# Unread matmuls in the first and the last tile, and three weight splits moved into the first tile, in a two-layer cross-attention kernel

## The diff under test

`keep_busy(bank, n)` issues n matmuls of 128x128 by 128x512 f16 into a bank that is free at that point; nobody reads them, and the next real matmul overwrites the bank. They are put ahead of one key group (8 matmuls of 128x128 f32) and of the first query (20) in the head, ahead of each of tile 0's 32 maxima (1 each), of the first scores of tiles 0 and 1 (16 and 26), and all through B of the last tile (4 ahead of each of the four transposes, 6 ahead of the query, 5 and then 15 times 1 ahead of the maxima, 12 and then 9 times 1 ahead of the scores, 14 ahead of the projection). The splits of Wo, w1 and w2 move from behind tile 0's maxima to three places between them, on ACT and on DVE, and PE waits for `v1r` instead of `w23` ahead of its first step.

```diff
@@ -105,7 +105,7 @@
 
 
 PRE_ACT = Steps(nums("ch{}", C) + by_chunks("wk") + nums("sq{}", B + 1) + ["small_k"] + by_chunks("wq") + ["kh0", "kh1", "kh2", "small_v"]
-                + by_chunks("wv") + ["kh3", "small_q", "small_o", "k1h0", "k1h1"] + nums("ve{}", B) + by_chunks("wo", "w1", "w2"))
+                + by_chunks("wv") + ["kh3", "small_q", "small_o", "k1h0", "k1h1"] + by_chunks("wo") + ["ve0", "ve1"] + by_chunks("w1") + ["ve2"] + by_chunks("w2") + ["ve3"])
 PRE_POOL = Steps(nums("cl{}", C) + ["r", "ve"])
 PRE_PE = Steps("k0 rb k1 k2 k3 kk".split() + nums("v{}", B) + ["vr", "vv", "vvr"])
 
@@ -117,7 +117,7 @@
 PRE_DVE = Steps(["inv", "cnt", "cntv", "cntm", "cntr", "mc", "mg"] + by_chunks("wk") + ["ms", "mr0", "mr", "pw", "sc", "scr", "rm", "small_k", "ct"]
                 + key_steps(0) + ["kl0"] + key_steps(1) + ["wq0", "wq1", "kl1"] + key_steps(2) + ["wq2", "wq3", "kl2"] + key_steps(3)
                 + ["small_v", "kl3", "k1l0", "k1l1", "e", "er"] + by_chunks("wv") + ["small_q", "small_o"]
-                + ["vr", "v1", "v1r0", "v1r"] + by_chunks("wo", "w1", "w2"))
+                + by_chunks("wo", "w1", "w2") + ["vr", "v1", "v1r0", "v1r"])
 
 
 PE_F = Steps(["xb"] + order_qm() + ["mt"])
@@ -940,18 +940,19 @@
             act.wait_ge(pre_dve, PRE_DVE.upto(0, "kl3"))
             q_hi(0, 0)
             q_hi(0, 1)
+            weight_hi("wo")
             value_rows(0)
             value_rows(1)
+            weight_hi("w1")
             q_hi(0, 2)
             value_rows(2)
+            weight_hi("w2")
             q_hi(0, 3)
             value_rows(3)
             store_values()
             neg_max(0)
             store_values1()
             store_keys1()
-            for n in ("wo", "w1", "w2"):
-                weight_hi(n)
             act.wait_ge(late_in, 48)
             act.wait_ge(keys_out, 16)
             act.wait_ge(keys_rest_out, 16)
@@ -1387,6 +1388,7 @@
             small_lo("small_o")
             q_lo(0, 0)
             q_lo(0, 1)
+            weight_lo("wo")
             maxima(0, 0)
             maxima(0, 1)
             maxima(0, 2)
@@ -1395,6 +1397,7 @@
             maxima(0, 5)
             maxima(0, 6)
             maxima(0, 7)
+            weight_lo("w1")
             q_lo(0, 2)
             maxima(0, 8)
             maxima(0, 9)
@@ -1404,6 +1407,7 @@
             maxima(0, 13)
             maxima(0, 14)
             maxima(0, 15)
+            weight_lo("w2")
             q_lo(0, 3)
             maxima(0, 16)
             maxima(0, 17)
@@ -1423,8 +1427,6 @@
             maxima(0, 29)
             maxima(0, 30)
             maxima(0, 31)
-            for n in ("wo", "w1", "w2"):
-                weight_lo(n)
             dve.wait_ge(late_in, 48)
             dve.wait_ge(values1_out, 16 * (B + 1))
             step(1, 0, None)
@@ -1452,6 +1454,10 @@
                     ins = split_chunk(dst, lhs, rhs, c, chunks)
                 return ins
 
+
+            def keep_busy(bank, n):
+                for _ in range(n):
+                    pe.matmul(bank[:, :], WQ[:, 0, 0, 0:P], WQ[:, 1, 0, :], start=True, stop=True)
 
             def act_done(name):
                 pe.wait_ge(pre_act, PRE_ACT.upto(0, name))
@@ -1530,6 +1536,8 @@
             def max_unit(f, n):
                 m, s, half = n // 8, n % 8 // 2, n % 2
                 bank = free_f(f, f"m{n}")
+                if static_first(f):
+                    keep_busy(bank, 1)
                 if n % 8 == 0:
                     pe.wait_ge(act_f, ACT_F.upto(f, f"qh{m}"))
                 if n == 0:
@@ -1546,11 +1554,13 @@
 
             def scores_rest(a, q):
 
+                bank = free_a(a, f"r{q}")
+                if q == 0 and early(a):
+                    keep_busy(bank, (16, 26)[a])
                 if q == 0:
                     pe.wait_ge(stack0_in, N_STACK * (a + 1))
                     pe.wait_ge(max0_in, 16 * a + 16)
                     pe.wait_ge(keys0_in, N_KEYS0 * batch_of(a) + N_KEYS0)
-                bank = free_a(a, f"r{q}")
                 for g in range(G0):
                     ins = pe.matmul(bank[32 * g:32 * g + 32, :], Kst[0:97, 4 * g + q, REST:SK],
                                     Qst[0:97, 4 * g + q, :], start=True, stop=True)
@@ -1603,6 +1613,8 @@
 
             def x2_transpose(b_, s):
                 bank = free_b(b_, f"x2t{s}")
+                if static_last(b_):
+                    keep_busy(bank, 4)
                 pe.wait_ge(dve_b, DVE_B.upto(b_, f"x2_{s}"))
                 for c in range(C):
                     ins = pe.transpose(bank[:, c * P:(c + 1) * P], ybuf[:, s, c * P:(c + 1) * P], ident[:, :])
@@ -1610,6 +1622,8 @@
 
             def query1(b_, k):
                 bank = free_b(b_, "q") if k == 0 else ring_b[bank_b("q")]
+                if k == 0 and static_last(b_):
+                    keep_busy(bank, 6)
                 if k == 0:
                     pe.wait_ge(dve_b, DVE_B.upto(b_, "x2l3"))
                 ins = split_chunk(bank[:, :], lambda p, c: WQ1[:, p, c, :], lambda q, c: XS[:, q, c, :], k, C)
@@ -1619,6 +1633,8 @@
             def max_unit1(b_, n):
                 s, j = n // 4, n % 4
                 bank = free_b(b_, f"m{n}")
+                if static_last(b_):
+                    keep_busy(bank, 5 if n == 0 else 1)
                 if n == 0:
                     pe.wait_ge(act_b, ACT_B.upto(b_, "qh"))
                     pe.wait_ge(kv1_in, N_IMAGE1 * batch_of(b_) + N_IMAGE1)
@@ -1633,6 +1649,8 @@
                 ins.then_inc(pe_b, 1)
 
             def scores1(b_, g, j):
+                if static_last(b_):
+                    keep_busy(free_b(b_, f"s{g}{j}" if j < 4 else f"r{g}"), 12 if g == 0 and j == 4 else 1)
                 if g == 0 and j == 4:
                     pe.wait_ge(stack1_in, N_STACK * (b_ + 1))
                     pe.wait_ge(max1_in, 16 * b_ + 16)
@@ -1664,6 +1682,8 @@
 
             def project_out1(b_, m):
                 bank = free_b(b_, f"xo{m}")
+                if m == 0 and static_last(b_):
+                    keep_busy(bank, 14)
                 if m == 0:
                     pe.wait_ge(dve_b, DVE_B.upto(b_, "ol"))
                 split_matmul(bank[:, :], lambda p, c: WO1[:, p, c, m * P:(m + 1) * P],
@@ -1941,8 +1961,11 @@
                     for n in range(4):
                         ffn_out(b_, 3, n)
 
+            pe.wait_ge(const_ready, 8)
+            act_done("wk0")
+            for _ in range(8):
+                pe.matmul(pairs[1][:, 0, 0:P], ident[:, :], ident[:, :], start=True, stop=True)
             keys_of(pairs[1], 0)
-            pe.wait_ge(const_ready, 8)
             pe.wait_ge(pre_pool, PRE_POOL.upto(0, "r"))
             for b in range(B):
                 pe.transpose(psum[0][:, b * P:(b + 1) * P], rsc[:, b:b + 1].to_broadcast([P, P]), ident[:, :])
@@ -1961,6 +1984,8 @@
             ins.then_inc(pre_pe, 1)
             dve_done("wq3")
 
+            for _ in range(20):
+                pe.matmul(ring_f[bank_f("q0")][:, :], WKV[:, 0, 0, 0, 0:P], WKV[:, 0, 0, 1, :], start=True, stop=True)
             query(0, 0, 0)
             query(0, 0, 1)
             query(0, 0, 2)
@@ -2016,7 +2041,7 @@
             max_unit(0, 30)
             max_unit(0, 31)
             max_transpose(0)
-            dve_done("w23")
+            dve_done("v1r")
             act_done(f"ve{B - 1}")
             step(1, 0, None)
             step(2, 1, 0)
```

## The computation

```python
# layer 0, 16 heads of 32
Q = heads(rmsnorm(x, g_q) @ Wq); K = heads(rmsnorm(ctx, g_c) @ Wk); V = heads(rmsnorm(ctx, g_c) @ Wv)
attn = softmax(Q @ K.T * 32**-0.5)
x = rmsnorm(x + merge(attn @ V) @ Wo, g_out)
# layer 1, 8 heads of 16
attn = softmax(heads(x @ W_q) @ heads(ctx @ W_k).T / 4.0)
X = x + merge(attn @ heads(ctx @ W_v)) @ W_o
out = relu(X @ w1.T + b1) @ w2.T + b2 + X
```

## Baseline

| | before |
|---|---|
| median of 3 runs | 1507.36 us (1506.51 to 1510.23) |
| profiled execution, its own time | 1514.83 us |
| its span in the profile | 1513.1 us |
| PE busy | 1402.1 us (93%) |
| DVE busy | 1024.8 us (68%) |
| ACT busy | 655.7 us (43%) |
| chain that ended last: PE / DVE / issue / ACT | 74% / 12% / 5% / 5% |

### One profiled run, no edit

One profiled execution on the slowest core, in us unless ns is written; L12 is line 12 of the kernel. 1 busy time (PEld: TensorE's weight loads), 2 busy tenths in 40 slices (PEclk: granted clock), 3 DMA queues, 4 the chain that ended last, 5 costly groups with the idle time before them and its releaser, 6 DMA issues.

```text
span 1513.1 us, 25640 instructions
## 1 busy us (share of the span) xinstructions
PE 1402.1 (93%) x7861; PEld 560.5 (37%) x7861; DVE 1024.8 (68%) x1961; ACT 655.7 (43%) x1301; POOL 302.4 (20%) x303
## 2 busy tenths in 40 slices
PE   5658699999999999999999999999999999998967
PEld 3222234434343434343343434343443434342322
DVE  6644468686867677686868676776868686766534
ACT  5233252635454453535354544525363535425221
POOL 5002121222212121222221121212222211211101
PEclk9868799999999999999999999999999999999959
DMA  9860404123060504032140505041331405030000
GB/s 300 160 178 1 126 12 125 40 71 97 2 176 23 153 11 139 24 107 61 52 130 17 153 11 153 11 129 39 104 83 39 130 7 153 11 95 14 26 13 28
DMA packets 95105, 121.19 MB, mean 80 GB/s; under 512 B 18529, under 2 KB 55905, under 8 KB 95073
## 3 DMA queue, kind: packets, MB, share of 16 engines
q1 hardware_dynamic: 91056, 117.78, 27.8%
q10 hardware_dynamic: 4016, 3.01, 0.6%
HBM read 66.67 MB, written 22.22 MB: 59 GB/s over the span
## 4 chain that ended last, share of the span: by engine, by line
PE 74%; DVE 12%; issue 5%; ACT 5%; DMA 1%; SPq 1%; ACTq 0%; POOL 0%; DVEq 0%
PE pair L1445 42%; PE pair L1537 4%; PE pair L1591 4%; PE pair L1575 3%; PE pair L1579 3%; PE pair L1561 3%; PE pair L1625 2%; DVE XH L1151 2%; PE pair L1658 2%; DVE mx L1049 2%; PE pair L1662 2%; PE pair L1608 2%; PE pair L1642 1%; ACT Pr L757 1%; DVE XT L1146 1%
## 5 line engine op out<-in xcount | busy, mean ns | idle before, releaser
L1445 PE MATMUL pair<-XH,W 128*128 128x512 f16 x1536 | 360.0, 379 | 2.1 <-DVE XH L1151 1.6
L1049 DVE TENSOR_REDUCE mx<-pair 128x2 f32<-128x308 f32 x512 | 227.1, 470 | 113.7 <-PE pair L1537 112.5
L1445 PEld LDWEIGHTS pair<-XH,W 128*128 128x128 f16 x1536 | 148.8, 98 | 161.0 <-DVE XH L1157 3.6
L1445 PE MATMUL pair<-AT,WQ 128*128 128x512 f16 x768 | 198.7, 388 | 7.0 <-DVE WQ L984 6.6
L1445 PE MATMUL pair<-WO,AO 128*128 128x512 f16 x768 | 187.1, 381 | 4.1 <-POOL AO L631 4.1
L749 ACT ACTIVATE Pr<-pair 128x512 f32<-128x512 f32 x256 | 143.6, 605 | 74.0 <-PE pair L1561 72.4
L631 POOL TENSOR_TENSOR AO<-ybuf,AO 128x512 f16<-128x512 f32 x64 | 87.0, 1370 | 337.0 <-ACT AO L763 337.0
L1114 DVE TENSOR_REDUCE mx<-pair 128x2 f32<-128x308 f32 x256 | 116.5, 476 | 50.2 <-PE pair L1625 49.0
L1537 PE MATMUL pair<-img,Qs 128*128 128x308 f16 x512 | 127.2, 300 | 13.6 <-DVE mx L1049 10.6
L635 POOL TENSOR_TENSOR ry<-msy,mhalf 128x1 f32<-128x1 f32 x64 | 42.4, 670 | 420.2 <-DVE msy L1090 420.2
L796 ACT ACTIVATE Pr<-pair 128x512 f32<-128x512 f32 x160 | 88.5, 595 | 75.9 <-PE pair L1647 68.2
(11 more groups left out here) (167 smaller groups left out, 1921.2 us busy)
## 6 DMA issues: line engine op xcount, KB each, us to landing
Qst<-Qs SPq DMA_DIRECT2D x192, 128.0 KB, 9.8
xin<-x SPq DMA_DIRECT2D x16, 1024.0 KB, 7.9
xt_in<-xt SPq DMA_DIRECT2D x16, 1024.0 KB, 10.4
xres<-x SPq DMA_DIRECT2D x16, 1024.0 KB, 5.5
out<-outb SPq DMA_DIRECT2D x64, 256.0 KB, 2.0
Q1st<-Q1s SPq DMA_DIRECT2D x192, 32.0 KB, 1.8
img<-stacks_d SPq DMA_DIRECT2D x12, 154.0 KB, 9.8
values_d<-Pr ACTq DMA_DIRECT2D x1, 1344.0 KB, 5.0
```

The lines of the kernel that those rows point to most:

```text
L1049: dve.tensor_reduce(mx[:, s, 4 * m + 2 * half:4 * m + 2 * half + 2], ring_f[bank_f(f"m{n}")][:, 0:UNIT].rearrange("p (h k) -> p h k", h=2) ...
L1445: ins = pe.matmul(dst, lhs(p, c), rhs(q, c), start=c == 0 and n == 0, stop=c == chunks - 1 and n == len(PASSES) - 1)
```

## A guess before measuring

PE at full clock was taken to set the pace from about 200 to 1430 us, so only the head and last tile could gain: 3 + 2 + 6 = 11 us, giving 1496 us, range 1485 to 1506 us.

## Measured

The kernel now needs 1.0% less time.

The kernel went from 1507.36 us to 1493.76 us (medians of 5 runs each, 1506.51 to 1510.23 and 1491.92 to 1495.12). The ratio is 0.990, with a 95% interval of 0.9888 to 0.9912: 13.6 us faster, 2.2 us better than the forecast of 1496.

What follows compares the result with a forecast made beforehand.

Steps and rivals of the forecast that it cites:

- The last tile: Last tile, where PE waits at half clock: full clock gives 9 us, less 3 us for fillers that do not hide.
- the query's 12 matmuls: Last tile: they took 5.29 us at half clock; a full clock gives 2.6 us.
- the four groups of eight value matmuls: Last tile: about 1.9 us each at half clock; a full clock gives 3.6 us.
- the stretch of the projection: Last tile, projection: a full clock gives 1.3 us.
- The cost: Last tile: the fillers do not all hide, as at a maximum's 0.45 us round trip; 3 us taken off.
- the 1.5 us that the forecast gave for other places: Rest of the last tile: a full clock gives about 1.5 us.
- The moved splits: Head: splits of Wo, w1 and w2 on ACT moved into waits for PE; 3 us counted, not the whole 8.5.
- the store of the values: Head: said to hold ACT once the splits move; issued by about 101, 5.0 us to land, ending near 106.
- The head's clock: Head and tile 1's first scores: better clock may give 4 us, less about 2 us for the 32 maxima.
- the 2: Head: about 2 us lost on the 32 maxima, which are paced by DVE and get a filler each.
- the 4: Ahead of the values' store in the head and in tile 1's first scores: a better clock may give 4 us.
- The way to the other side: Fillers too sparse to lift the clock cost about 0.43 us each; about 10 us more, 1517 us; slower: chance 0.10.

## Review

### Why the prediction was right, and which terms were off

The forecast was 11 us off 1507.4, in three terms; 13.6 us were measured. Two causes carry the outcome, each shown by a kernel that has it alone: with the weight splits moved and nothing else the kernel took 6.3 us less (1501.44 against 1507.77 us), and with the unread matmuls of the last tile and nothing else it took 6.1 us less (1501.65 us). Both together, without any unread matmul in the head, took 1495.22 us (ratio 0.993, 0.9903 to 0.9957), which agrees with the two added. That is 11 of the 13.6 us; the rest is within the intervals. With the unread matmuls of the head alone the kernel took 1507.81 us, no change.

*The last tile, forecast 6 us (9 from the clock less 3 of cost): right.* The mechanism was the granted clock. With unread matmuls of 512 columns it was 1.00 over the last tile, without them 0.68, and that stretch took 47.72 us in place of 53.82. With as many unread matmuls of 64 columns at the same places the clock was 0.62 and the time 1508.24 us, as before the change. So it was not enough to have a matmul in front of each wait; what the clock gives back is the gain. The terms that can be read apart held: the query's 12 matmuls went from 5.29 to 2.63 us (2.7, forecast 2.6), the four groups of eight value matmuls from 7.53 to 4.15 us (1.93, 1.86, 1.84 and 1.90 us against 1.06, 0.99, 1.06 and 1.04; 3.4, forecast 3.6), and the stretch of the projection, from the split attention output to the first hidden matmuls, from 7.57 to 6.38 us (1482.51 to 1490.08 before, 1460.77 to 1467.15 after; 1.2, forecast 1.3). The cost was there as well, at least 1.0 of the forecast 3 us: the stretch of maxima went from 7.71 to 8.71 us (1452.54 to 1460.25 before, 1433.12 to 1441.83 after), though PE's clock was at full, since each has an unread matmul in front of it. The rest of the cost, and the 1.5 us that the forecast gave for other places, were not read apart.

The two levels can be read from one row each: 12 query matmuls of 512 columns in 5.29 us are 0.44 us each, and 39 feed-forward matmuls in 8.61 us are 0.22 us each. The Trainium skill, page "TensorE: Matmul & The Clock Gate", section "Wait — 56ns, not 53.3ns?", gives 426.7 ns and 215.7 ns for back-to-back matmuls of that width at 1.2 and 2.4 GHz; this trace agrees within 4%. The section "What's actually happening" of the same page says that activity releases the throttle; the two kernels with 512 and with 64 columns, at 1.00 and 0.62, agree with that.

*The moved splits, forecast 3 us: the step that failed.* The prediction saw that the 12 splits stood in front of tile 0's exponentials on ACT, but it held that the store of the values would stop ACT until about 106 us, and so counted 3 us of what it put at 8.5. The 12 splits themselves took 6.17 us on ACT (0.36, 1.65 and 4.16 in the chain of before). That store was taken to be issued at about 101 us; the trace of before has it at 83.2 us, with 5.0 us to landing, so it was long over. With the splits moved alone, ACT passed from its last store straight to the squares at 100.34 us, and the first exponentials came at 102.89 us, against 109.24 us in a trace with the splits last. Counted from the negated maxima, so that the clock ahead of them plays no part, that is 6.8 us in each of four traces with the splits moved and 12.8 us in each of four with the splits last: 6.0 us, twice the forecast. The middle of the kernel did not take that shift back: the last output of tile 14 came at 1420.53 us in the one trace and at 1428.16 us in the other, 7.6 us apart.

*The head's clock, forecast 2 us net (4 less 2): the 2 held, the 4 is open.* The prediction had no row for the 4. The cost was sized right: the maxima of tile 0 are paced by DVE through two banks, an unread matmul starts only when its bank has been read, and it makes the interval between maxima in one bank 1.09 us in place of 0.88. With the 32 taken out of the whole change, the stretch from the first query matmuls to the negated maxima took 43.89 us in place of 46.09, at equal times of the matmul groups: 2.2 us. The gain differs from one execution to the next, since the head's clock does so without unread matmuls, too: the negated maxima came at 96.09 to 98.99 us in five traces with none in the head, at 96.44 and 97.28 us with all of them, and at 94.57 us without the 32. With the splits last, the head's unread matmuls changed the kernel's time by nothing that could be measured, though the clock from 60 to 100 us was 1.00 with them and 0.88 without. With the splits moved, the whole change took 1493.76 us and the same without any unread matmul in the head 1495.22, which the intervals do not tell apart. Without the 32 alone it took 1491.17 us, 4.05 us less than without any. That points to a gain from the longer blocks, but the intervals of the two ratios overlap (0.9877 to 0.9924 and 0.9903 to 0.9957), and it is not shown.

*The way to the other side, 1517 us, did not come:* it needed the clock to stay at half under the unread matmuls of the last tile, and it was 1.00.

### What to carry to other kernels

When work that nobody needs yet stands between the last result of one stage and the first instruction of the next, look for a stretch in which its engines wait for PE and put it there; to size the gain, look up when each transfer that could be the next bound is really issued, instead of taking one issue in the chain for another.

Unread matmuls pay where PE waits for long, its own matmuls lie on the path and the clock has fallen; they must be long enough to hold the granted clock up, which the clock column shows. In front of units that another engine paces through two banks they cost time even at full clock, so place them in the long waits, and check each stretch apart: here the last tile gained 6.1 us, and the head nothing as long as the splits stood behind it. A stretch whose clock differs from one execution to the next is judged by medians, not by one pair of traces.

### What the runs showed of the hardware that was not expected

The clock's rise is not worth time by itself. In the head it went from 0.88 to 1.00 over 40 us, and with the splits last the kernel gained nothing (1507.81 us); the single unread matmuls among the maxima alone cost 2.2 us of what it gave. And PE's busy time is no sign of it: the last tile had 38.65 us of PE busy with the unread matmuls of 64 columns and 38.63 us with those of 512, in windows of 54 and 48 us at a granted clock of 0.62 and 1.00, as the useful matmuls take longer at half clock (the query's 12 took 5.13 us in the one and 2.63 in the other).

One kernel's executions differ more than one part of the change is worth: 28 runs of the kernel before ranged from 1502.94 to 1514.18 us. In the profiled execution of before the 24 matmuls ahead of tile 0's ninth maximum took 7.04 us, in an execution with the same head 5.35 us, so the clock falls at different places from one execution to the next.
